# The second down product of the last attention chunk, run in two parts around V's second half and the probability products

## The chip, the cores and the metric

The kernel runs on one core of one Trainium2 chip. The metric is the device time of one execution in microseconds (us), as the median of several runs.

## The reference

One transformer block on `x` of shape 2 x 2048 x 512 in float32: latent attention, then a ternary feed-forward part, each followed by a layer norm and a residual sum. Cut to what matters:

```python
h = layernorm(x)
Q = h @ Wq.T + bq;  V = h @ Wv.T + bv                 # 16 heads of 32
logits = einsum('bhtd,lhd->bhtl', Q, latent) / sqrt(32)   # 64 latents a head
top, idx = top_k(logits, 4);  w = softmax(top)
weighted = sum over the 4 of w * latent[idx]
y = (weighted + V) @ Wo.T + bo
x = x + layernorm(y)
g = layernorm(x)
hidden = silu(g @ wu.T) * (g @ wg.T)                  # wu, wg, wd: ternary weights, 2048 wide
x = x + layernorm(hidden @ wd.T)
```

## The kernel before

The 4096 rows are cut into 8 chunks of 512 rows, and a chunk into 4 tiles (t = 0 to 3) of 128 rows. Every engine has a program written out by hand. `bodies` (L343) runs it stage by stage: "first", "second", "mid" (a loop over chunks 2 to 6), "last" and "tail". A stage works on the attention of chunk i and, beside it, on the feed-forward part of chunk i - 1. "last" is the last stage with attention (chunk 7, with the feed-forward part of chunk 6); "tail" is the feed-forward part of chunk 7 alone.

Products of high precision are made of float16 halves: a value is split into a high and a low part, and each product takes two or three matmuls. TensorE's program of a stage (L513 to L750) is, in order: Q, the 16 up and gate products with the logits among them, and then, from L732 on, the end of the stage, which the change touches:

- `v(m)` (L590): V for 128 columns, 12 matmuls, into one of the four PSUM banks of `ring`. The accumulation stays open, as `weigh` adds to it.
- `down(t)` (L675): the down product of tile t, 16 pieces of `hT` by 2 halves, 32 matmuls into bank t of the PSUM tensor `ug` (in "last", tiles 2 and 3 go to `ring`). At its end it increments `dn_done`, for which VectorE's statistics `f_a(t)` (L1504) wait.
- `weigh(a)` (L618): the probabilities, transposed in `PT`, times the latents, 24 small matmuls into the open V banks. `weigh(0)` waits for `p_t`, the landing of all four DMA transposes `pt(t)` (L414).
- `wo(t)` (L633): the output product of tile t, 12 matmuls. `wo(0)` waits, every three matmuls, for the next low part of `qaT` (`a_lo`, L645).

Between `weigh` and `wo` lies a chain on two other engines: ScalarE's `vw(m)` (L923) takes a V bank to `p32` and makes its high part in `qaT`; GpSimd's `low_a(m)` (L1154) makes the low part and increments `a_lo`. Four such steps stand one behind the other, and `vw(m)` waits for `low_a(m - 2)`.

Ahead of `weigh` lies another chain: VectorE runs in order `f_a(0)`, `f_b(0)` (the statistics and scales of the first down product, with GpSimd's power in between, `rstd_f`, L1200), and then `probs_lo(3)` (L1499), the low part of the last tile's probabilities. Only then does SyncE's queue issue `pt(3)`. Behind `wo(t)` VectorE runs `y_a(t)` (L1540: bias, statistics), `y_b(t)` and `y_c(t)` (L1558, L1578: residual and second layer norm), ScalarE and VectorE split the rows for the tail, and SyncE issues their transposes into `X1T` (`t2`, L402).

Of the kernel before, what the change touches and what calls it, by code (L numbers as in the profile page):

```python
# [30 lines left out]
NE = E // P  # L31
# [49 lines left out]
def build(nc, x, Wq, Wv, Wo, small, bo, Wu, Wg, Wd, out):  # L81
    NCH = x.shape[0] * x.shape[1] // CH
    with ExitStack() as ctx:
# [3 lines left out]
        def sem(name):  # L87
            return ctx.enter_context(nc.semaphore(name))
# [116 lines left out]
        dn_done = sem("dn_done")  # L205
# [26 lines left out]
        def wait(eng, s, c, per, n):  # L232


            v = c * per + max(n, 0)
            if not isinstance(v, int) or v > 0:
                eng.wait_ge(s, v)
# [89 lines left out]
        def down_bank(kind, t):  # L327

            if kind == "last" and t >= 2:
                return ring[:, plans["last"][("WO", 0, t - 2)][0], :]  # L330
            return ug[:, t, :]
# [180 lines left out]
        def _(pe):  # L512
            def body(i, kind, att, ffn, nxt):  # L513
# [76 lines left out]
                def v(m):  # L590
                    if kind == "first":

                        wait(pe, l_ready, i, 8, m + 1)
                        if m == 0:
                            pe.wait_ge(wt_lo[1], KD)
                        bank = ug[:, m, :]
                    else:
                        bank = ring[:, bank_of("VW", 0, m), :]
                    last = project(1, bank, m, False)
                    if m == KD - 1:  # L600
                        last.then_inc(v_read, 1)
# [16 lines left out]
                def weigh(a):  # L618

                    banks = [plan[("VW", 0, 2 * a + s)][0] for s in range(2)]  # L620
                    if a == 0:
                        wait(pe, p_t, i, 16 * TT, 16 * TT)
                        pe.sem_inc(own_wait_pe, 1)
                    for n, (b, c) in enumerate(((0, 0), (0, 1), (1, 0))):
                        for r in range(4):
                            for s in range(2):
                                rows = slice(64 * s, 64 * s + 64)
                                last = pe.matmul(ring[32 * r:32 * r + 32, banks[s], :], latV[b][rows, 4 * a + r, :],  # L628
                                                 PT[rows, c, 4 * a + r, :], start=False, stop=(n == 2), skip_group_check=True)
                                if n == 2 and r == 3:  # L630
                                    last.then_inc(vw_done, 1)

                def wo(t):  # L633
                    bank = bank_of("WO", 0, t)
                    if kind == "first":

                        wait(pe, l_ready, i, 8, 6 if t < 2 else 8)
                        if t == 0:
                            pe.wait_ge(wt_lo[2], KD)
                    n = 0  # L640
                    for k in range(KD):
                        if kind == "first" and t % 2 == 0:
                            wait(pe, (va_lo, a_lo)[t // 2], i, KD, k + 1)
                        elif t == 0:
                            wait(pe, a_lo, i, KD, k + 1)  # L645
                        for a, b in ((0, 0), (0, 1), (1, 0)):
                            n += 1
                            last = pe.matmul(ring[:, bank, :], qaT[a][:, k, t * P:(t + 1) * P], wT[2][b][:, k, :],  # L648
                                             start=(n == 1), stop=(n == 3 * KD))
                    last.then_inc(wo_done, 1)  # L650
# [21 lines left out]
                    if half != 0:  # L672
                        last.then_inc(ug_done, 1)

                def down(t):  # L675

                    wait(pe, h32_ready, j, NE, NE - 1 if t < 2 else NE)
                    if kind == "second" and t == 0:
                        pe.wait_ge(tern_ready, len(TERN_ORDER))
                    if kind == "last" and t >= 2:  # L680

                        wait(pe, y_ready, i, TT, t - 1)
                    for e in range(NE):
                        if t == 0:
                            wait(pe, h_lo, j, NE, e + 1)
                        for a in range(2):
                            last = pe.matmul(down_bank(kind, t), hT[:, a, e, t * P:(t + 1) * P], td[:, e, :],  # L687
                                             start=(e == 0 and a == 0), stop=(e == NE - 1 and a == 1))
                    last.then_inc(dn_done, 1)

                if kind == "first":
                    pe.wait_ge(consts, 2)
# [39 lines left out]
                if att:  # L732
                    v(0)
                    v(1)
                    down(0)
                    if nxt:
                        down(1)
                    v(2)
                    v(3)
                    weigh(0)  # L740
                    weigh(1)
                    down(2 if nxt else 1)
                    for t in range(TT):
                        wo(t)
                    if kind == "last":
                        down(2)
                    down(3)
                else:
                    for t in range(TT):
                        down(t)  # L750

            bodies(pe, body)


# [1049 lines left out]
```

## Time and profile before

| | us |
|---|---|
| median of 3 runs (lowest to highest) | 1067.64 (1067.34 to 1067.97) |
| the profiled execution, its own time | 1068.46 |
| its span, first to last instruction | 1066.6 |
| TensorE busy in the span | 973.9 (91%) |
| VectorE / GpSimd / ScalarE busy | 731.8 / 542.1 / 514.5 |
| share of TensorE in the chain that ended last | 76% |
| mean granted TensorE clock (1 is full speed) | 0.966 |

The profile is of one execution; its span is 1.9 us shorter than that execution's own time, the rest lies around the instructions. Its own time is 0.82 us above the median of the three runs. A view by time gives the start of a row, its length, the engine, the line and the operation, and in brackets how long the engine stood idle before it and what ended that. Matmuls overlap, so a matmul's length (0.38 us) is longer than the distance from one to the next (0.216 us).

### The profile page before, as it was taken

To read this page: it belongs to the slowest core of one execution; us is meant where nothing else is said; L and a number is where in the kernel's file an instruction comes from. 1 tells how busy PE (TensorE), PEld (TensorE's weight loads), DVE (VectorE), ACT (ScalarE), POOL (GpSimd) and SP (SyncE) were. 2 spreads that over 40 slices of the span, in tenths; PEclk is the share of its full clock that TensorE was granted. 3 is DMA by queue.
4 is the path that set the end of the run, shared out by engine and by line. 5 is a ranking of instruction groups with operands and counts; after the bars stand their busy time and mean duration, and the time that the engine had idled before them with its cause. 6 is when DMAs were issued, how large, how long until landed. Compare 5 with 4: busy or idle time off the path is not lost.

```text
span 1066.6 us, 17867 instructions
## 1 busy us (share of the span) xinstructions
PE 973.9 (91%) x5738; PEld 473.3 (44%) x5738; DVE 731.8 (69%) x2668; ACT 514.5 (48%) x803; POOL 542.1 (51%) x448
## 2 busy tenths in 40 slices
PE   2654598899999999999999999999999999989997
PEld 1421343344544454444544454445544454435443
DVE  6884679837698469937797569936896568836431
ACT  4784685544553455444452454444453454423321
POOL 2364434664465545655455546655465646633332
PEclk9866899899999999999999999999999999999999
DMA  8933601343213331143122341234122311212001
GB/s 252 395 88 60 178 11 20 99 97 72 70 24 57 98 100 20 26 93 83 56 40 58 80 100 20 40 89 91 38 40 59 89 41 21 40 40 61 0 1 40
DMA packets 149334, 76.94 MB, mean 72 GB/s; under 512 B 135824, under 2 KB 135824, under 8 KB 148112
## 3 DMA queue, kind: packets, MB, share of 16 engines
q1 hardware_dynamic: 149264, 76.18, 28.3%
q8 instruction: 23, 0.38, 0.1%
q14 instruction: 47, 0.39, 0.1%
HBM read 34.21 MB, written 8.39 MB: 40 GB/s over the span
## 4 chain that ended last, share of the span: by engine, by line
PE 76%; DVE 9%; ACT 5%; issue 4%; POOL 3%; DMA 2%; SPq 0%; POOLq 0%; DVEq 0%; ACTq 0%
PE ug L670 38%; PE ug L687 17%; PE ring L538 11%; PE ring L648 7%; PE ring L584 2%; PE ring L628 1%; DMA PT<-halves 1%; DVE Lr L1475 1%; DVE halves L1433 1%; ACT xn L838 1%; POOL halves L1152 1%; DMA x_in<-in_x 1%; DMA X1T<-halves 1%; DVE stx L1571 1%; DVE row L1548 1%
## 5 line engine op out<-in xcount | busy, mean ns | idle before, releaser
L1175 POOL TENSOR_TENSOR hT<-ugt,hT 128x512 f16<-128x512 f32 x128 | 166.3, 1300 | 172.5 <-ACT hT L953 172.5
L670 PE MATMUL ug<-X1T,TU 128*128 128x512 f16 (+1 forms) x1152 | 246.4, 357 | 8.2 <-DVE ugt L1443 5.6
L670 PE MATMUL ug<-X1T,TG 128*128 128x512 f16 (+1 forms) x1152 | 244.8, 355 | 0.0
L687 PE MATMUL ug<-TD,hT 128*128 128x512 f16 x960 | 213.0, 382 | 5.1 <-issue 5.1
L946 ACT ACTIVATE ugt<-ug,cu 128x512 f32<-128x512 f32 x128 | 87.9, 687 | 208.3 <-PE ug L670 207.3
L670 PEld LDWEIGHTS ug<-X1T,TU 128*128 128x128 f16 x1152 | 110.8, 98 | 117.9 <-DVE ugt L1443 6.6
L670 PEld LDWEIGHTS ug<-X1T,TG 128*128 128x128 f16 x1152 | 112.7, 98 | 108.7 <-issue 0.2
L1438 DVE SCALAR_TENSOR_TENSOR ugt<-ugt,ug 128x512 f32<-128x512 f32 x128 | 87.4, 682 | 104.8 <-ACT ugt L946 103.7
L687 PEld LDWEIGHTS ug<-TD,hT 128*128 128x128 f16 x960 | 93.8, 98 | 122.1 <-issue 12.1
L1475 DVE MATCH_REPLACE8 Lr<-v,Lb 128x68 f32<-128x68 f32 x512 | 102.4, 212 | 0.2 <-issue 0.2
L538 PE MATMUL ring<-XT,wq_hi 128*128 128x512 f16 (+1 forms) x288 | 80.5, 367 | 17.4 <-DMA XT<-Lr 11.5
L1508 DVE BATCH_NORM_STATS2 stf<-ug 128x6 f32<-128x512 f32 x30 | 20.8, 694 | 109.1 <-PE ug L687 109.1
L1443 DVE SCALAR_TENSOR_TENSOR ugt<-ugt,ug 128x512 f32<-128x512 f32 x128 | 87.9, 687 | 4.4
L1169 POOL TENSOR_TENSOR p<-Lb,r 128x1024 f32<-128x1024 f32 x32 | 61.3, 1915 | 56.0 <-issue 34.3
L1162 POOL TENSOR_TENSOR Lb<-Lb,v 128x1024 f32<-128x1024 f32 x32 | 62.9, 1967 | 37.2 <-DVE Lr L1475 37.2
L953 ACT ACTIVATE hT<-ugt 128x512 f16<-128x512 f32 x128 | 79.5, 621 | 4.3 <-DVE ugt L1443 4.3
L1453 DVE MAX8 v<-Lb 128x8 f32<-128x64 f32 x512 | 68.9, 209 | 2.3 <-ACT Lb L898 1.7
L538 PE MATMUL ring<-XT,wv_hi 128*128 128x512 f16 x224 | 66.6, 379 | 0.0
L921 ACT ACTIVATE halves<-p 128x1024 f16<-128x1024 f32 x31 | 32.5, 1048 | 52.3 <-POOL p L1169 47.8
L648 PE MATMUL ring<-wo_hi,qaT_hi 128*128 128x512 f16 x128 | 51.0, 398 | 6.4 <-POOL qaT_lo L1147 6.0
L538 PE MATMUL ring<-XT,wq_lo 128*128 128x512 f16 (+1 forms) x144 | 52.7, 366 | 0.0
L648 PE MATMUL ring<-wo_lo,qaT_hi 128*128 128x512 f16 x128 | 50.9, 397 | 0.0
(199 smaller groups left out, 1435.1 us busy)
## 6 DMA issues: line engine op xcount, KB each, us to landing
out_dram<-Lr SPq DMA_DIRECT2D x32, 256.0 KB, 3.1
x_in<-in_x SPq DMA_DIRECT2D x7, 1024.0 KB, 5.4
x<-in_x SPq DMA_DIRECT2D x28, 256.0 KB, 3.3
PT<-in_Wd SPq DMA_DIRECT2D x8, 512.0 KB, 7.8
hT<-in_Wu SPq DMA_DIRECT2D x4, 512.0 KB, 10.4
hT<-in_Wg SPq DMA_DIRECT2D x4, 512.0 KB, 15.2
x_in<-in_Wd SPq DMA_DIRECT2D x4, 512.0 KB, 4.9
x_in<-in_x SPq DMA_DIRECT2D x4, 256.0 KB, 4.1
```

Source lines behind the costliest of these rows:

```text
L538: last = pe.matmul(bank[:, cols], wT[w][a][:, k, m * P:(m + 1) * P], XT[:, b, k, cols], start=(n == 1), stop=(stop and n == 3 * KD), skip_ ...
L648: last = pe.matmul(ring[:, bank, :], qaT[a][:, k, t * P:(t + 1) * P], wT[2][b][:, k, :], start=(n == 1), stop=(n == 3 * KD))
L670: last = pe.matmul(ug[:, 2 * (e % 2) + s, cols], w[:, k, e * P:(e + 1) * P], X1T[:, b, k, cols], start=(k == 0 and b == 0), stop=(k == KD ...
L687: last = pe.matmul(down_bank(kind, t), hT[:, a, e, t * P:(t + 1) * P], td[:, e, :], start=(e == 0 and a == 0), stop=(e == NE - 1 and a == 1))
L946: act.activation(ugt[:, e % 2, :], ug[:, 2 * (e % 2), :], ACT.Tanh, scale=cu[:, 0:1]).then_inc(tanh_ready, 1)
L953: act.activation(hT[:, 0, e, :], ugt[:, 2 + e % 2, :], ACT.Copy).then_inc(h_hi, 1)
L1162: pool.tensor_tensor(buf, buf, v8[:, t % 2, :, 0:1].broadcast_to([P, H, NL]), ALU.subtract).then_inc(shifted, 1)
L1175: pool.tensor_tensor(hT[:, 1, e, :], ugt[:, 2 + e % 2, :], hT[:, 0, e, :], ALU.subtract).then_inc(h_lo, 1)
L1438: dve.scalar_tensor_tensor(out=ugt[:, e % 2, :], in0=ugt[:, e % 2, :], scalar=1.0, in1=ug[:, 2 * (e % 2), :], op0=ALU.add, op1=ALU.mult).t ...
L1443: dve.scalar_tensor_tensor(out=ugt[:, 2 + e % 2, :], in0=ugt[:, e % 2, :], scalar=HS, in1=ug[:, 2 * (e % 2) + 1, :], op0=ALU.mult, op1=ALU ...
L1453: last = dve.max(v8[:, t % 2, h, :], Lb[:, t % 2, h, 0:NL])
L1475: last = dve.match_replace(Lr[:, h, :], v8[:, t % 2, h, :], Lb[:, t % 2, h, :], HIT)
```

## The change

In the stage "last" `down(1)` no longer stands as a whole behind `weigh(1)`: its pieces 0 to 7 (16 matmuls) run straight behind `down(0)`, ahead of `v(2)`, and its pieces 8 to 15 (16 matmuls) behind `weigh(1)`. The accumulation in bank 1 of `ug` stays open in between. `dn_done` is incremented behind the second part. The stages "second" and "mid" (`nxt` is true there) keep their order.

```diff
-                def down(t):
+                def down(t, of=range(NE)):
 
                     wait(pe, h32_ready, j, NE, NE - 1 if t < 2 else NE)
...
-                    for e in range(NE):
+                    for e in of:
...
-                    last.then_inc(dn_done, 1)
+                    if NE - 1 in of:
+                        last.then_inc(dn_done, 1)
...
                     down(0)
-                    if nxt:
-                        down(1)
+                    down(1, range(NE if nxt else NE // 2))
                     v(2)
                     v(3)
                     weigh(0)
                     weigh(1)
-                    down(2 if nxt else 1)
+                    if nxt:
+                        down(2)
+                    else:
+                        down(1, range(NE // 2, NE))
                     for t in range(TT):
                         wo(t)
```

On TensorE, behind the end of `down(0)` (L687, into `ug`) and ahead of `v(2)` (L538, into `ring`), in the stage "last":

```order
 L687 MATMUL ug<-TD,hT 128x512 [waits h_lo]
 L687 MATMUL ug<-TD,hT 128x512
+L687 MATMUL ug<-TD,hT 128x512 [waits h32_ready]
+L687 MATMUL ug<-TD,hT 128x512 x15
 L538 MATMUL ring<-XT,wv_hi 128x512 [waits l_ready]
 L538 MATMUL ring<-XT,wv_hi 128x512
```

Sixteen matmuls of `down(1)` now stand ahead of V's second half, with a wait for `h32_ready` of their own.

On TensorE, at the end of the probability products (L628) and ahead of the first output product (L648), in the same stage:

```order
 L628 MATMUL ring<-PT,latV_lo 32x512 x8
 L687 MATMUL ug<-TD,hT 128x512 [waits h32_ready]
-L687 MATMUL ug<-TD,hT 128x512 x31
+L687 MATMUL ug<-TD,hT 128x512 x15
 L648 MATMUL ring<-wo_hi,qaT_hi 128x512 [waits a_lo,a32_ready]
 L648 MATMUL ring<-wo_lo,qaT_hi 128x512
```

Sixteen matmuls of 32 are left between the last probability product and the first output product.

## Rows read from the trace of the kernel before

**Rows 1.** The page, part 1: busy time of the engines.

```profile
PE 973.9 (91%) x5738; PEld 473.3 (44%) x5738; DVE 731.8 (69%) x2668; ACT 514.5 (48%) x803; POOL 542.1 (51%) x448
```

**Rows 2.** Chain that ended last, 925 to 985 us: start, length, what.

```profile
931.69 0.71 DVE stf L1508
...
934.05 1.15 DVE halves L1501
...
935.35 4.33 DMA PT<-halves
...
939.82 2.76 PE ring L628 x31
```

**Rows 3.** Timeline of TensorE, "last" stage, 915 to 985 us.

```profile
924.58 7.07 PE L687 MATMUL ug<-TD,hT 128*128 128x512 f16 x32
931.49 0.59 PE L538 MATMUL ring<-XT,wv_hi 128*128 128x512 f16 x2
...
936.45 0.38 PE L538 MATMUL ring<-XT,wv_lo 128*128 128x512 f16 x1
939.82 1.06 PE L628 MATMUL ring<-PT,latV_hi 64*32 64x512 f16 x16 [2.99 <-DMA PT<-halves]
940.62 0.68 PE L628 MATMUL ring<-PT,latV_lo 64*32 64x512 f16 x8
...
942.51 7.17 PE L687 MATMUL ug<-TD,hT 128*128 128x512 f16 x32
949.52 0.38 PE L648 MATMUL ring<-wo_hi,qaT_hi 128*128 128x512 f16 x1
...
951.46 0.38 PE L648 MATMUL ring<-wo_hi,qaT_hi 128*128 128x512 f16 x1
```

**Rows 4.** Timeline of TensorE, last pass of "mid", 820 to 845 us.

```profile
824.47 0.38 PE L538 MATMUL ring<-XT,wv_lo 128*128 128x512 f16 x1
824.78 0.62 PE L628 MATMUL ring<-PT,latV_hi 64*32 64x512 f16 x16
825.23 0.40 PE L628 MATMUL ring<-PT,latV_lo 64*32 64x512 f16 x8
...
826.20 7.08 PE L687 MATMUL ug<-TD,hT 128*128 128x512 f16 x32
```

**Rows 5.** Windows: PE, PEld, DVE, ACT, POOL busy (count), granted clock, DMA share, GB/s.

```profile
939.80:942.50 2.70, 2.68 (x48) 0.94 (x48) 0.00 (x0) 1.11 (x2) 0.00 (x0) 0.50 0.03 6
...
824.78:826.20 1.42, 1.42 (x49) 0.60 (x49) 0.00 (x0) 1.28 (x2) 0.02 (x1) 1.00 0.00 0
...
982.90:985.00 2.10, 2.10 (x10) 0.96 (x11) 1.20 (x2) 0.57 (x1) 1.16 (x1) 1.00 0.35 129
```

**Rows 6.** Timelines of ScalarE and GpSimd, "last" stage, 915 to 985 us.

```profile
941.36 0.69 ACT L929 ACTIVATE p<-ring,bvs 128x512 f32<-128x512 f32 x1 [6.50 <-PE ring L628]
...
945.46 2.40 POOL L1156 TENSOR_TENSOR qaT_lo<-p,qaT_hi 128x512 f16<-128x512 f32 x2 [0.27 <-ACT qaT_hi L934]
951.08 0.55 POOL L1116 TENSOR_TENSOR rsf<-vaf,nh 128x1 f32<-128x1 f32 x1 [3.22 <-DVE vaf L1513]
```

**Rows 7.** Timelines of GpSimd and TensorE, "second" stage, 226 to 244 us.

```profile
237.69 2.40 POOL L1156 TENSOR_TENSOR qaT_lo<-p,qaT_hi 128x512 f16<-128x512 f32 x2 [0.41 <-ACT qaT_hi L934]
...
240.14 0.39 PE L648 MATMUL ring<-wo_hi,qaT_hi 128*128 128x512 f16 x1 [0.42 <-POOL qaT_lo L1156]
```

**Rows 8.** Timeline of VectorE, "last" stage, 915 to 985 us.

```profile
952.31 0.75 DVE L1548 SCALAR_TENSOR_TENSOR row<-ring,clo,bo_b 128x512 f32<-128x512 f32 x1 [0.23 <-PE ring L648]
...
954.90 0.75 DVE L1548 SCALAR_TENSOR_TENSOR row<-ring,clo,bo_b 128x512 f32<-128x512 f32 x1 [0.58 <-PE ring L648]
```

**Rows 9.** Bounds: GpSimd, TensorE in the timeline; landing of L421's transposes.

```profile
925.65 2.14 POOL L1175 TENSOR_TENSOR hT<-ugt,hT 128x512 f16<-128x512 f32 x1
...
982.87 1.90 PE L670 MATMUL ug<-X1T,TU 128*128 128x512 f16 x8 [1.29 <-DVE ugt L1443]
...
DMA to landing us min/median/max: 4.3/4.3/5.8
```

## Prediction

> **What bounds the kernel now.** I read the page first: TensorE is busy for 91% of the span [rows 1], so what can be won there is its gaps. The chain of waits around the edited code names the gap. `down(0)` ends, VectorE takes its statistics at 931.69, then splits the last tile's probabilities at 934.05, and the DMA transpose of that tile runs from 935.35 for 4.33 us [rows 2]; only then do the probability products start, at 939.82. TensorE's timeline shows the other side: V's second half has its last matmul at 936.45, and the engine stands idle for 2.99 us until the transpose lands [rows 3]. The chain to the landing begins at the end of `down(0)` and holds neither V's second half nor `down(1)`. Work put in between can fill the gap without moving the landing.
>
> The gap has a second cost. The 48 probability matmuls take 942.51 - 939.82 = 2.69 us here [rows 3], but 826.20 - 824.78 = 1.42 us in the last pass of the loop, where no gap stands ahead of them [rows 4]. The windows show why: the granted clock was 0.50 here and 1.00 there [rows 5], that is 1.2 and 2.4 GHz.
>
> **The change, part by part.** No matmul is added or removed; the added wait for `h32_ready` was met before `down(0)` ended, and no DMA is moved. I follow TensorE from 931.49, where V's second half starts now [rows 3]. A down product takes 931.49 - 924.58 = 6.91 us for 32 matmuls, 0.216 us each.
>
> 1. The first part, 16 x 0.216 = 3.46 us, goes ahead of V's second half. In the loop the probability products begin 0.31 us after the start of V's last matmul [rows 4]; without a wait they would thus begin at 936.45 + 0.31 = 936.76 here, and with 3.46 us of work put in at 940.22. The landing releases them at 939.82, so 0.40 us before they are reached: the gap is gone. It cost 939.82 - 936.76 = 3.06 us.
> 2. With no gap I take the full clock for them, 1.42 us as in the loop, not 2.69: 1.27 us won. They end at 941.64.
> 3. The second part takes 3.46 us, to 945.10. The 32 matmuls cost 949.52 - 942.51 = 7.01 us before, the first of them still at the low clock, so another 0.10 us is won. Up to here 3.06 + 1.27 + 0.10 = 4.43 us.
> 4. What was hidden under `down(1)` now has only half of it as cover. ScalarE began `vw(0)` at 941.36, which is 0.06 us after the first 24 probability matmuls (940.62 + 0.68), and GpSimd ended the fourth low part at 945.46 + 2.40 = 947.86 [rows 3, 6]: 6.50 us, all of it work on those two engines. In the new order the 24 matmuls take 825.23 + 0.40 - 824.78 = 0.85 us [rows 4], so `vw(0)` begins at 940.22 + 0.85 + 0.06 = 941.13 and the fourth low part ends at 947.63. TensorE begins `wo(0)` at 945.10, has nine matmuls before it needs that part, and stands there from 945.10 + 9 x 0.216 = 947.04. A restart behind such a part took 240.14 - (237.69 + 2.40) = 0.05 us in the "second" stage [rows 7], so it goes on at 947.68: **a new wait of 0.64 us.** The tenth matmul of `wo(0)` began at 951.46 [rows 3]: 951.46 - 947.68 = **3.78 us earlier** (4.43 - 0.64, but for rounding).
> 5. What is queued behind. GpSimd's `rstd_f(1)` waited for VectorE before, at 951.08 [rows 6]; now it stands behind the fourth low part, at 947.63. VectorE was free 1.00 us after its start (952.31 - 0.23 - 951.08) [rows 6, 8], so now at 948.63, where `y_a(0)` could start at 947.68 + (952.31 - 951.46) = 948.53. This 0.1 us is lost in the 0.58 us that VectorE stands idle before `y_a(1)` [rows 8]. From `y_a(1)` on VectorE's statistics and splits run on to the tail's transposes, and TensorE's `wo`, `down(2)` and `down(3)` move with them: all of it by 3.78 us. The tail has nothing of a fixed time, so the end moves by as much.
>
> The nearest rows bound the terms. Above: no wait at `wo(0)`, 4.43 us. Below: a low part beside VectorE's work may take longer; another such GpSimd split took 2.14 us beside VectorE [rows 9] instead of half of 2.40 us [rows 6], +0.94 us on the last one, a gain of 2.84 us. The new place of `f_a(1)` is beside the third and fourth low parts. I take no stretch, since the same statistics run beside the fourth low part in the loop. A transpose that lands after 5.8 us instead of 4.33 [rows 9] gives 1.47 us, less 0.40 of slack: a gain of 2.71 us.
>
> The sum against the profiled execution's own time is 1068.46 - 3.78 = 1064.68 us. That execution is 0.82 us above the median of the runs, so the forecast is 1067.64 - 3.78 = **1063.9 us**.
>
> **The rivals.**
>
> *The clock gives less than 1.27 us.* The idle array's return to full clock may differ from run to run. If the runs behind the median did not fall to the low clock in the gap, they had 1.27 + 0.10 us less to lose: the gain is 951.46 - 1.37 - 947.68 = 2.41 us, 1065.2 us. For it speaks that the profiled execution is 0.82 us above the median; against it, that its gap and its low clock are plain. If the probability products keep the low clock after the change, they end at 942.91, `vw(0)` begins 1.54 us into them, at 941.76, and its chain ends at 948.26; TensorE comes to the tenth matmul at 942.91 + 3.56 + 1.94 = 948.41: a gain of 3.05 us, 1064.6 us. Against that speaks the loop's 1.00 with no gap ahead [rows 5].
>
> The Trainium skill ("TensorE: Matmul & The Clock Gate", Part 1) says that the same kernel can run a different number of matmuls at half rate from run to run; by that rule the lower gain would be seen in some runs of before. No run here shows it yet.
>
> *A term is longer:* the stretched low part or the late transpose above, a gain of 2.7 to 2.8 us, 1064.8 to 1064.9 us.
>
> *The change doesn't fill the gap.* If the landing moved 3.46 us later with the inserted work, the gap would stay as it is and the probability products, still at the low clock, would begin at 943.28; `vw(0)` would begin at 944.82, its chain end at 951.32, and the gain would be 951.46 - 951.37 = 0.09 us: 1067.5 us. For this the transpose would have to depend on V or on `down(1)`; the chain shows that it doesn't.
>
> *Slower: the clock falls at the new wait.* If the 0.64 us before the tenth matmul of `wo(0)` put TensorE at half rate, each matmul after it would cost another 0.216 us. The point from which this decides is 3.78 / 0.216 = 17.5 matmuls. At half rate through the other 39 of the output products they would end at 947.68 + 39 x 0.432 = 964.5 instead of 959.88 as before (949.52 + 48 x 0.216), the tail's start would follow, some 4.6 us later, and part of this would be hidden behind VectorE: some 1071.5 us. Against it: a gap of 1.29 us stands before the tail's third up product, and the clock after it is 1.00 [rows 9, 5].
>
> The Trainium skill ("TensorE: Matmul & The Clock Gate", A second HAM failure mode) speaks for this rival: small idle times between groups of matmuls that go round PSUM banks made the clock swing between its two rates in another kernel. By that rule the added change of bank and the new wait would cost throughput; the rows after the gaps of 0.42 and 1.29 us here show none.
>
> **How the numbers follow.** A difference under 0.2%, 2.1 us, can't be told from no change here. The forecast has 0.60, the clock's rival 0.20 (0.12 for 1065.2, 0.08 for 1064.6), the longer terms 0.09, no filling 0.07, slower 0.04. Of the 0.12 a third may be measured within 0.2%, as 2.41 us is near the bound: faster 0.60 + 0.20 + 0.09 - 0.04 = 0.85, same 0.07 + 0.04 = 0.11, slower 0.04. The range runs from no new wait (1067.64 - 4.43 = 1063.2, less 0.2 of the runs' own spread) to the clock's smaller gain (1065.2, and 0.3 of the spread): 1063.0 to 1065.5. It holds the first three cases.
>
> **What would show it.** In the changed profile: no idle time ahead of the first L628 matmuls of "last", and a granted clock of 1.00 over them (1.42 us, step 2); an idle time of some 0.6 us inside `wo(0)`, ended by GpSimd's L1156 (step 4); the tail shifted as one piece (step 5). A gap left ahead of L628 would make step 1 wrong, a clock of 0.50 there step 2, and an end that moves by less than the tenth matmul of `wo(0)` step 5.

## The result, and the profile after

The changed kernel takes 1063.78 us (median of 6 runs, 1062.33 to 1065.0) against 1067.38 us before (6 runs, 1066.97 to 1067.97): 3.60 us less. The ratio is 0.9969, with a 95% interval from 0.9958 to 0.9979, so 0.21% to 0.42% faster. 1063.9 us was forecast. The profiled execution took 1065.0 us, its span is 1063.2 us.

TensorE's timeline of the stage "last" in the changed kernel, which answers to [rows 3] (line numbers in the functions behind `down` are 1 to 3 higher now):

```profile
924.94 10.52 PE L687 MATMUL ug<-TD,hT 128*128 128x512 f16 x48
...
940.57 0.63 PE L628 MATMUL ring<-PT,latV_hi 64*32 64x512 f16 x16
941.01 0.40 PE L628 MATMUL ring<-PT,latV_lo 64*32 64x512 f16 x8
...
941.99 3.63 PE L687 MATMUL ug<-TD,hT 128*128 128x512 f16 x16
945.46 0.38 PE L648 MATMUL ring<-wo_hi,qaT_hi 128*128 128x512 f16 x1
...
947.24 0.38 PE L648 MATMUL ring<-wo_hi,qaT_lo 128*128 128x512 f16 x1
948.03 0.39 PE L648 MATMUL ring<-wo_hi,qaT_hi 128*128 128x512 f16 x1 [0.41 <-POOL qaT_lo L1159]
```

The first row holds 48 matmuls now, `down(0)` and half of `down(1)`. Ahead of the first L628 row no idle time is left, where 2.99 us stood. A new idle time stands inside `wo(0)`, ended by GpSimd's low part. The first down product begins at 924.94, not 924.58: this execution came to the stage 0.36 us later, in code that was not changed. All comparisons of places below take this 0.36 us off.

The granted clock in windows of the changed kernel (columns as in [rows 5]), over the probability products, the rows behind them and the new wait:

```profile
940.20:941.70 1.50, 1.50 (x51) 0.60 (x48) 0.00 (x0) 0.22 (x1) 0.00 (x0) 1.00 0.04 11
...
946.00:948.00 2.00, 1.62 (x8) 0.41 (x5) 0.75 (x3) 0.71 (x2) 1.92 (x3) 1.00 0.00 0
948.00:952.00 4.00, 3.97 (x19) 1.85 (x20) 2.64 (x7) 0.78 (x1) 2.26 (x3) 1.00 0.01 4
```

The last column but two is the clock: 1.00 over the probability products, where it was 0.50, and 1.00 around the new wait too.

The chain that ended last, from the probability products to `y_a(1)`, in the changed kernel (it answers to [rows 2]):

```profile
935.46 5.18 PE ring L538 x24
940.64 0.85 PE ring L628 x24
941.49 0.69 ACT p L932
...
946.82 1.16 POOL qaT_lo L1159
947.99 0.04 issue
948.03 3.43 PE ring L648 x15
951.46 0.03 issue
951.48 0.76 DVE row L1551
```

The DMA transpose has left the chain. TensorE runs without a break to the first 24 probability matmuls, then ScalarE and GpSimd hold the path for their four steps, and TensorE takes over at the tenth matmul of `wo(0)`. GpSimd's and VectorE's rows at the end of that stretch, against [rows 6, 8]:

```profile
945.58 2.39 POOL L1159 TENSOR_TENSOR qaT_lo<-p,qaT_hi 128x512 f16<-128x512 f32 x2 [0.28 <-ACT qaT_hi L937]
947.93 0.55 POOL L1119 TENSOR_TENSOR rsf<-vaf,nh 128x1 f32<-128x1 f32 x1
```

```profile
948.89 0.75 DVE L1551 SCALAR_TENSOR_TENSOR row<-ring,clo,bo_b 128x512 f32<-128x512 f32 x1
...
951.48 0.75 DVE L1551 SCALAR_TENSOR_TENSOR row<-ring,clo,bo_b 128x512 f32<-128x512 f32 x1 [0.58 <-PE ring L648]
```

`rstd_f(1)` now waits for nothing but the low part ahead of it, and the 0.58 us of idle time before `y_a(1)` are the same as before.

### The profile page after: what moved, and what is told of

Read it like the earlier page. It is cut to its first block, busy times and chain, and to the rows that moved or that the text cites. A ratio compares the mean times of both kernels' runs of the same rounds, so it can differ in the third digit from the quotient of the medians.

```text
span 1063.2 us, 17867 instructions
## 1 busy us (share of the span) xinstructions
PE 971.3 (91%) x5738; PEld 472.3 (44%) x5738; DVE 731.6 (69%) x2668; ACT 514.8 (48%) x803; POOL 542.1 (51%) x448
## 4 chain that ended last, share of the span: by engine, by line
PE 76%; DVE 9%; ACT 5%; issue 4%; POOL 3%; DMA 2%; SPq 0%; POOLq 0%; DVEq 0%; ACTq 0%
PE ug L670 38%; PE ug L687 17%; PE ring L538 12%; PE ring L648 7%; PE ring L584 2%; PE ring L628 1%; DVE Lr L1478 1%; DVE halves L1436 1%; ACT xn L841 1%; POOL halves L1155 1%; DMA X1T<-halves 1%; DVE stx L1574 1%; DMA x_in<-in_x 1%; DVE row L1551 1%; POOL p L1172 1%
## 5 line engine op out<-in xcount | busy, mean ns | idle before, releaser
L687 PE MATMUL ug<-TD,hT 128*128 128x512 f16 x960 | 212.0, 381 | 5.1 <-issue 5.1
L687 PEld LDWEIGHTS ug<-TD,hT 128*128 128x128 f16 x960 | 93.7, 98 | 120.8 <-issue 10.3
L538 PE MATMUL ring<-XT,wq_hi 128*128 128x512 f16 (+1 forms) x288 | 79.9, 365 | 17.7 <-DMA XT<-Lr 11.5
L538 PE MATMUL ring<-XT,wv_hi 128*128 128x512 f16 x224 | 66.6, 379 | 0.0
L648 PE MATMUL ring<-wo_hi,qaT_hi 128*128 128x512 f16 x128 | 50.5, 395 | 6.9 <-POOL qaT_lo L1150 6.0
L538 PE MATMUL ring<-XT,wq_lo 128*128 128x512 f16 (+1 forms) x144 | 52.4, 364 | 0.0
L648 PE MATMUL ring<-wo_lo,qaT_hi 128*128 128x512 f16 x128 | 50.5, 395 | 0.0
```

Of the source, the lines that this page charges most:

```text
L538: last = pe.matmul(bank[:, cols], wT[w][a][:, k, m * P:(m + 1) * P], XT[:, b, k, cols], start=(n == 1), stop=(stop and n == 3 * KD), skip_ ...
```

## The experiments

Runs of one kernel differ by 2 us and more, and the profiled executions come to the edited code at different times. So beside the ratio each experiment is read by a distance inside its profile: from the start of the first down product in the stage "last" to the end of the span, which is given to 0.1 us. Before it is 1066.6 - 924.58 = 142.02 us, in the changed kernel 1063.2 - 924.94 = 138.26 us, 3.76 us less.

My theory is the prediction's: a gap of 3.06 us and 1.37 us of low clock go, and 0.64 us of a new wait come. The rivals: the clock's share is not there in timed runs; or only the filled gap counts, whatever is left behind it as cover; or the landing still sets the time.

| kernel | ratio to before (95%) | distance, us | against before, us |
|---|---|---|---|
| after_again: the change | 0.9955 (0.9941 to 0.9969) | 1063.0 - 924.71 = 138.29 | -3.73 |
| fill_only | 0.9987 (0.9978 to 0.9996) | 1062.6 - 921.50 = 141.10 | -0.92 |
| split7 | 0.9955 (0.9941 to 0.9968) | 1062.3 - 924.34 = 137.96 | -4.06 |
| whole_ahead | 0.9994 (0.9984 to 1.0003) | 1065.2 - 923.50 = 141.70 | -0.32 |
| early_only | 0.9963 (0.9949 to 0.9976) | 1062.9 - 923.70 = 139.20 | -2.82 |
| early_split8 | 0.9968 (0.9956 to 0.9980) | 1061.2 - 922.84 = 138.36 | -3.66 |
| early_split4 | 0.9951 (0.9938 to 0.9965) | 1062.0 - 924.37 = 137.63 | -4.39 |

The first four were timed together (before: 1068.08 us, 21 runs), the last three together (before: 1068.1 us, 10 runs). The same distance can be taken to the start of the tail's last statistics, which the chain gives to 0.01 us: 1059.06 - 924.58 = 134.48 us before, 1055.62 - 924.94 = 130.68 us in the changed kernel, 3.80 us less. The kernels of the table come out at 3.78, 0.97, 4.15, 0.34, 2.91, 3.76 and 4.41 us less, in its order, each within 0.03 us of the gain that the theory gives.

**The change again.** No edit.

> The changed kernel once more, timed beside the others. My theory (the gap of 3.06 us and the low clock's 1.37 us go, a new wait of 0.64 us comes): 3.8 us under the kernel before. The rival that the clock's share is not there in timed runs: 2.4 us under it.

The median is 1063.84 us. The interval, 3.3 to 6.3 us under before, holds 3.8 us and leaves 2.4 us out. The six runs of the result could not do that: their interval, 2.2 to 4.5 us, holds both.

**The gap filled with work that saves nothing.**

```diff
-                                             start=(e == 0 and a == 0), stop=(e == NE - 1 and a == 1))
+                                             start=(e == 0 and a == 0), stop=(e == of[-1] and a == 1))
...
-                        down(1, range(NE // 2, NE))
+                        down(1)
```

> Pieces 0 to 7 of the second down product run ahead of V's second half as in the change, but the whole product (pieces 0 to 15) runs again behind the probability products, so 16 matmuls are done twice: the gap is filled with work that saves nothing. My theory: the probability products start 0.40 us later than before, but at a granted clock of 1.00 in 1.42 us, the 32 matmuls behind them take 6.91 us, and no wait is left at the first output product: 1.27 + 0.10 - 0.40 = 0.97 us under the kernel before, all of it from the clock. The rival without a clock share in timed runs: 0.4 us above the kernel before.

TensorE's timeline of this kernel:

```profile
921.50 10.52 PE L687 MATMUL ug<-TD,hT 128*128 128x512 f16 x48
...
937.13 0.62 PE L628 MATMUL ring<-PT,latV_hi 64*32 64x512 f16 x16
...
938.55 7.08 PE L687 MATMUL ug<-TD,hT 128*128 128x512 f16 x32
945.47 0.38 PE L648 MATMUL ring<-wo_hi,qaT_hi 128*128 128x512 f16 x1
```

The probability products take 938.55 - 937.13 = 1.42 us and the 32 matmuls 945.47 - 938.55 = 6.92 us: the terms 1.27 and 0.10 of the sum, with no work taken off TensorE and 16 matmuls more on it. The profile has 0.92 us less than before, 0.97 expected, and the times have 0.4 to 2.3 us less. So sixteen matmuls of useless work made the kernel faster, and the clock's share is there in timed runs: the rival (0.4 us above before, a ratio of 1.0004) lies outside the interval. That each run of before has the whole share is not shown; at the interval's lower end (0.4 + 0.4) / 1.37, some six tenths of it, would be there.

**Seven pieces ahead.**

```diff
-                    down(1, range(NE if nxt else NE // 2))
+                    down(1, range(NE if nxt else 7))
...
-                        down(1, range(NE // 2, NE))
+                        down(1, range(7, NE))
```

> The change with 7 pieces (14 matmuls) ahead and 9 behind. My theory: the probability products are reached at the moment of the landing, 0.40 us earlier than with 8 pieces, so ScalarE's and GpSimd's chain ends 0.40 us earlier, and the wait inside the first output product shrinks to some 0.2 us: 4.2 us under the kernel before, 0.4 us better than the change. The rival that only the filled gap counts, whatever lies behind it: 3.8 us under it, as the change.

The times can't tell 0.4 us apart. The profile shows 4.06 us under before where 4.18 follows from the theory, 0.30 us better than the change, and TensorE's timeline shows where it comes from:

```profile
924.34 10.09 PE L687 MATMUL ug<-TD,hT 128*128 128x512 f16 x46
...
939.59 0.63 PE L628 MATMUL ring<-PT,latV_hi 64*32 64x512 f16 x16
...
946.20 0.38 PE L648 MATMUL ring<-wo_hi,qaT_hi 128*128 128x512 f16 x1
...
947.05 0.39 PE L648 MATMUL ring<-wo_hi,qaT_hi 128*128 128x512 f16 x1
```

Between the starts of the seventh and the tenth matmul of `wo(0)` lie 0.85 us instead of 3 x 0.216 = 0.65 us: the wait for the fourth low part has shrunk to 0.20 us.

**The whole product ahead.**

```diff
-                    down(1, range(NE if nxt else NE // 2))
+                    down(1)
...
-                    else:
-                        down(1, range(NE // 2, NE))
```

> All 32 matmuls of the second down product run ahead of V's second half, none behind the probability products. My theory: the probability products start at 943.67 on the clock of the profile of before, the fourth low part is ready 7.46 us later (951.13), and the first output product waits for it in several pieces, the longest some 2.2 us: 0.3 us under the kernel before, and up to 1.1 us above it if the clock falls in those waits. The rival that filling the gap is all that counts: 4.4 us under it.

TensorE's timeline, and the granted clock in windows of the same stretch (columns as in [rows 5]):

```profile
942.59 0.62 PE L628 MATMUL ring<-PT,latV_hi 64*32 64x512 f16 x16
...
946.22 0.38 PE L648 MATMUL ring<-wo_hi,qaT_hi 128*128 128x512 f16 x1 [2.14 <-POOL qaT_lo L1157]
947.37 0.39 PE L648 MATMUL ring<-wo_hi,qaT_hi 128*128 128x512 f16 x1 [0.34 <-POOL qaT_lo L1157]
948.80 0.39 PE L648 MATMUL ring<-wo_hi,qaT_hi 128*128 128x512 f16 x1 [0.61 <-POOL qaT_lo L1157]
950.04 0.39 PE L648 MATMUL ring<-wo_hi,qaT_hi 128*128 128x512 f16 x1 [0.41 <-POOL qaT_lo L1157]
```

```profile
945.00:948.00 3.00, 1.44 (x6) 0.43 (x6) 0.00 (x0) 2.85 (x5) 2.64 (x3) 1.00 0.00 0
948.00:952.00 4.00, 2.97 (x14) 1.12 (x14) 1.41 (x4) 1.50 (x3) 2.58 (x4) 1.00 0.00 0
```

The gap ahead of L628 is gone here as well, and nearly all of the gain with it: 0.32 us by the profile, 0.33 by the theory, and a ratio whose interval holds 1. The idle time has moved behind the probability products, as four waits for the four low parts. That the filled gap is all that counts is out (4.4 us), and the clock did not fall in these waits.

**The landing earlier.** Against the kernel before:

```diff
+                if kind == "last":
+                    probs_lo(3)
                 if ffn:
                     f_a(0)
                     f_b(0)
-                if att and not late:
+                if att and not late and kind != "last":
                     probs_lo(3)
```

> TensorE's order as in the kernel before; in the last stage with attention VectorE splits the last tile's probabilities ahead of the first down product's statistics, no longer behind them. My theory (the landing of the last transpose sets the gap): the split begins at 932.4 on the clock of the profile of before, not 933.97, the landing comes 1.57 us earlier, the gap is 1.5 us, and since a gap of 2.14 us kept the clock at 1.00 with the whole product ahead, the clock stays at 1.00: 1.57 + 1.37 = 2.9 us under the kernel before. The rival that the clock falls in this gap too: 1.6 us under it.

TensorE's timeline, and two windows from the start of the probability products on (columns as in [rows 5]):

```profile
923.70 7.07 PE L687 MATMUL ug<-TD,hT 128*128 128x512 f16 x32
...
937.36 0.62 PE L628 MATMUL ring<-PT,latV_hi 64*32 64x512 f16 x16 [1.41 <-DMA PT<-halves]
...
938.78 7.08 PE L687 MATMUL ug<-TD,hT 128*128 128x512 f16 x32
```

```profile
936.80:938.30 1.50, 0.94 (x40) 0.64 (x48) 0.00 (x0) 0.04 (x1) 0.38 (x1) 1.00 0.15 59
938.30:939.80 1.50, 1.50 (x29) 0.56 (x14) 0.00 (x0) 1.47 (x3) 0.11 (x1) 1.00 0.36 127
```

One function's place on VectorE shortens the gap from 2.99 to 1.41 us, and at 1.41 us the clock stays at 1.00 (the products take 1.42 us). The distance is 2.82 us shorter, 2.9 expected; 1.6 us, a ratio of 0.9985, lies outside the interval. As 1.6 us is also what would be left if timed runs had no share of the clock to win, this is a second experiment against that rival. The landing's chain, which begins at the end of `down(0)`, is thus what set the gap.

**The landing earlier, in the changed kernel.** The same edit on VectorE, on top of the change:

```diff
+                if kind == "last":
+                    probs_lo(3)
...
-                if att and not late:
+                if att and not late and kind != "last":
```

> The change (8 pieces ahead, 8 behind) with VectorE's earlier split as in early_only. My theory: TensorE reaches the probability products at 940.22, 2 us behind the landing now, and the chain behind them begins where it began in the change: 3.8 us under the kernel before, no better than the change, and the wait of 0.64 us inside the first output product stays. The rival that the landing still sets the time in the changed kernel: 1.6 us better than the change, 5.3 us under the kernel before.

```profile
943.36 0.38 PE L648 MATMUL ring<-wo_hi,qaT_hi 128*128 128x512 f16 x1
945.94 0.39 PE L648 MATMUL ring<-wo_hi,qaT_hi 128*128 128x512 f16 x1 [0.42 <-POOL qaT_lo L1159]
```

TensorE's timeline still has the idle time in `wo(0)`, and the distance is 3.66 us under before, no better than the change (3.76). 5.3 us, a ratio of 0.9950, is outside the interval: with 8 pieces ahead an earlier landing no longer helps.

**The landing earlier, with 4 pieces ahead and 12 behind.** The same edit on top of the change, and:

```diff
-                    down(1, range(NE if nxt else NE // 2))
+                    down(1, range(NE if nxt else 4))
...
-                        down(1, range(NE // 2, NE))
+                        down(1, range(4, NE))
```

> VectorE's earlier split with 4 pieces (8 matmuls) ahead and 12 behind. My theory: TensorE reaches the probability products at 938.49, 0.24 us behind the landing, and the 24 matmuls behind them (5.18 us) cover the chain to the fourth low part, so neither the gap nor the new wait is left: 4.4 us under the kernel before, 0.65 us better than the change. The rival that the wait inside the first output product has another cause than too little cover and stays: 3.8 us under it.

```profile
924.37 8.80 PE L687 MATMUL ug<-TD,hT 128*128 128x512 f16 x40
...
938.27 0.62 PE L628 MATMUL ring<-PT,latV_hi 64*32 64x512 f16 x16
...
944.88 0.38 PE L648 MATMUL ring<-wo_hi,qaT_hi 128*128 128x512 f16 x1
946.83 0.38 PE L648 MATMUL ring<-wo_hi,qaT_hi 128*128 128x512 f16 x1
```

In TensorE's timeline no idle time is left from the first down product to the last output product: the tenth matmul of `wo(0)` starts 946.83 - 944.88 = 1.95 us after the first, which is 9 x 0.216. The distance is 4.39 us under before, 4.43 expected, and 0.63 us under the change. The median, 1063.44 us, is the lowest of all here, but the times alone don't separate it from the change.

## Why the prediction came true, point by point

With 0.36 us taken off, the rows of the changed kernel stand against the prediction's places like this:

| step | predicted | in the profile after |
|---|---|---|
| 1: probability products begin, no gap | 940.22 | 940.57 - 0.36 = 940.21 |
| 2: their length at full clock | 1.42 | 941.99 - 940.57 = 1.42 |
| 3: the second part | 3.46 | 945.46 - 941.99 = 3.47 |
| 4: `vw(0)` begins | 941.13 | 941.49 - 0.36 = 941.13 |
| 4: the fourth low part ends | 947.63 | 945.58 + 2.39 - 0.36 = 947.61 |
| 4: the tenth matmul of `wo(0)` begins | 947.68 | 948.03 - 0.36 = 947.67 |
| 5: `y_a(0)` begins | 948.63 | 948.89 - 0.36 = 948.53 |
| 5: `y_a(1)` begins | 954.90 - 3.78 = 951.12 | 951.48 - 0.36 = 951.12 |

Step 4's wait was forecast at 0.64 us. Between the first and the tenth matmul of `wo(0)` lie 948.03 - 945.46 = 2.57 us, 0.63 us more than 9 x 0.216; the view shows 0.41 us as idle, as it counts from a matmul's modelled end. In step 5 GpSimd's power starts 0.04 us before the low part's row ends, and VectorE is free 0.1 us sooner than forecast; this stays hidden, as `y_a(1)` waits for TensorE. The end moved by 3.76 us inside the profile, 3.78 forecast.

One thing was sized less well. The forecast allowed the runs a spread of 0.2 to 0.3 us around their medians; the six runs of the change spread over 2.7 us, those of before over 1.0 us here and over more later. The median fell well inside the range, but a single run of 1062.33 us lies below it. That the median meets the forecast to 0.1 us is luck: the interval of the gain is 2.2 us wide, and the median of before was 1067.38, 1068.08 and 1068.1 us in the three groups of runs. The mechanism rests on the rows and the distances.

One sum of a rival is slightly off: with no gap filled, TensorE itself would come to the tenth matmul at 943.28 + 2.69 + 3.56 + 1.94 = 951.47, after the low part, so its gain would be nothing and not 0.09 us. Its time stays 0.1 us from what was stated.

The slower rival did not come: the clock around the new wait is 1.00, and it stays there behind four waits in a row in whole_ahead. The Trainium skill ("TensorE: Matmul & The Clock Gate", A second HAM failure mode) tells of a clock that swings where matmul groups go round PSUM banks with small idle times; the profiles of the change and of whole_ahead show 1.00 throughout this stretch. The Trainium skill ("TensorE: Matmul & The Clock Gate", Part 1) says that activity releases a clock which is throttled by default. The trace of fill_only agrees: more work ahead of the probability products, and they run in 1.42 us, not 2.69.

## What to carry to other kernels

When an engine waits for a chain, place independent work there, but count what the moved work was hiding at its old place: all of it moved gained 0.3 us, half of it 3.8 us, because another chain began where the first ended. With the landing where it was, the best split of those run was the one whose work ahead just meets the landing (7 pieces, by the profile; fewer were not run). Shortening the first chain, here by the place of one VectorE function, lets more of the work stay behind as cover. And price an idle TensorE by the rows after the gap too: a third of the saving here came from the half-rate matmuls behind it.

## What the runs showed of the hardware that was not expected

After a gap of 2.99 us the granted clock was 0.50, as [rows 3, 5] have it; after 2.14 us (whole_ahead) and 1.41 us (early_only) it was 1.00. Each length was seen in one profile, and the length alone doesn't decide. In the stage "second", ahead of the code that was edited, TensorE stands idle for 3.81 or 3.82 us before an up product in all nine profiles. First the row of before, then that of fill_only:

```profile
185.57 3.27 PE L670 MATMUL ug<-X1T,TU 128*128 128x512 f16 x8 [3.81 <-DVE ugt L1443]
```

```profile
183.27 1.90 PE L670 MATMUL ug<-X1T,TU 128*128 128x512 f16 x8 [3.81 <-DVE ugt L1446]
```

In fill_only and early_split8 these eight matmuls take 1.90 us, at a granted clock of 1.00; in the other seven profiles they take 3.22 to 3.60 us, and the clock falls to 0.50. So the same gap, in code that all nine kernels share, cost the clock in one execution and not in another, as the prediction's first rival supposed for the gap of "last"; how often that gap kept the clock in the timed runs is not shown. One run of before, 1064.22 us, is as short as the changed kernel, at a mean granted clock of 0.969 where the other nine of its group have 0.965 to 0.967; it left no trace, so where it kept the higher clock is open.

The profiled executions come to the first down product of "last" between 921.50 (fill_only) and 924.94 us (the change), 3.4 us apart, almost as much as the change is worth. The difference arises early: the first probability product of "second" begins between 226.14 and 229.58 us, and from there to "last" all nine take 695.0 to 695.4 us. Between the end of the 3.81 us gap and that product fill_only takes 226.14 - 183.27 = 42.87 us and the change 229.58 - 184.39 = 45.19 us, so 2.3 of the 3.4 us lie behind this gap. The first sixteen matmuls behind it alone take 190.74 - 184.39 = 6.35 us in the change and 186.74 - 183.27 = 3.47 us in fill_only. What the rest comes from is open. Distances from "last" on leave all this out, and agreed with the worked-out gains to 0.12 us.
